# Other layouts for the tokens, the filter taps and the values in the opening stage of a fused state-space, attention and feed-forward block

### What is the reference?

```python
K = 2.0 * real(einsum('hn,hnl->hl', Ct, exp(dtA * l)))     # (256, 1024) filter taps, 64 modes
Xf, Kf = rfft(x, n=2048, axis=1), rfft(K, n=2048, axis=1)
y = irfft(Xf * Kf.T, n=2048, axis=1)[:, :1024]
x = layernorm(x + layernorm(x + y + x * D))
...
attn = softmax(q @ k.T / 4)          # 16 heads of 16, 77 context rows; v = ctx @ Wv.T + bv
out = (attn @ v) @ Wo.T + bo
...
x = layernorm(x + mlp(x) + experts(x))   # gated feed-forward and product-key experts
```

### Which lines change?

Tokens lie in the order (16, 8, 8) on the partitions instead of (8, 8, 16), with the constants permuted to match, so that the reloads of `xS` and `zB` read 16 KB or 8 KB in one piece for each partition. The taps are moved by four transfers from `ktime` to `kQ` within SBUF, and their first stage is 128 products of 32 output rows each in place of 4 of 128 rows by 512 columns; `scr_t` and `scr_k` are gone. `phase` and `growth` lie elsewhere, so that the reload of `xS` no longer waits for `s_power`. The values for attention go out to memory, come back flat and are multiplied by a mask on GpSimd, in place of 44 TensorE instructions and more for the shifts. The order of loads and of steps (`PLACE`) differs.

```diff
-            for dst, n in ((fmat, "fmat"), (fai, "fai"), (wq[:, :, :], "wq"), (wo[:, :, :], "wo"),
-                           (ident[:, :], "ident")):
-                sp.dma_start(dst, t[n]).then_inc(s_mat, 16)
...
+            for dst, n in ((rows[:, :, :], "rows"), (head_mask[:, :], "head_mask"), (value_mask, "value_mask")):
+                sp.dma_start(dst, t[n]).then_inc(s_rows, 16)
+            sp.dma_start(fmat, t["fmat"]).then_inc(s_mat, 16)
             sp.wait_ge(s_xaw, 16 * 2 * NQ)
             sp.wait_ge(s_cm, 4)
+            for h in range(2):
+                sp.dma_start(xS[:, 8 * h:8 * h + 8, :].rearrange("p r n -> p (r n)"),
+                             scr_x[h].rearrange("a b s r n -> (a b s) (r n)")).then_inc(s_xb[h], 16)
+            sp.wait_ge(s_kbz, 1)
+            sp.dma_start(t["scr_v"].rearrange("b h k d -> k (b h) d"),
+                         vaug.rearrange("k b h d -> k (b h) d")).then_inc(s_vw, 16)
             sp.wait_ge(s_power, 2)
-            for q in range(NQ):
-                sp.dma_start(xS[16 * q:16 * q + 16, 0:NSLOT, :],
-                             scr_x[q].rearrange("r s n -> s r n")).then_inc(s_xb, 16)
+            sp.dma_start(ftap, t["ftap"]).then_inc(s_ftap, 16)
+            for dst, n in ((fai, "fai"), (wq[:, :, :], "wq"), (wo[:, :, :], "wo"), (ident[:, :], "ident")):
+                sp.dma_start(dst, t[n]).then_inc(s_late, 16)
...
                 sp.wait_ge(s_kdone, hf + 1)
-                sp.dma_start(scr_t[hf], ktime).then_inc(s_kw[hf], 16)
-                sp.wait_ge(s_kw[hf], 16)
-                taps = scr_t[hf].rearrange("i j n -> (i j) n").rearrange("(c q s) n -> c s q n", c=NC, q=NQ)
                 if hf:
                     sp.wait_ge(s_ka, 4)
-                for c in range(NC):
-                    sp.dma_start(kQ[16 * c:16 * c + 16, :, :], taps[c]).then_inc(s_kq[hf], 16)
-                for h in range(2):
-                    sp.wait_ge(s_kae, 4 * hf + 2 * h + 2)
-                    sp.dma_start(scr_k[hf, :, 8 * h:8 * h + 8].rearrange("q r s n -> (r s) q n"),
-                                 kA[hf][:, h]).then_inc(s_kaw[hf], 16)
-                sp.wait_ge(s_kaw[hf], 16 * 2)
-                for q in range(NQ):
-                    sp.dma_start(kS[hf][16 * q:16 * q + 16, 0:NSLOT, :],
-                                 scr_k[hf, q].rearrange("r s n -> s r n")).then_inc(s_kb[hf], 16)
+                for high in range(QUAD):
+                    sp.dma_start(kQ[HALF * high:HALF * high + HALF, :, :],
+                                 ktime[:, NQ * high:NQ * high + NQ, :]).then_inc(s_kq[hf], 16)
...
-                for i in range(4):
-                    h, qh = divmod(i, 2)
-                    if i >= 2 or hf:
-                        pe.wait_ge(s_kae, 4 * hf + max(i - 1, 0))
-                    mm(bank[6 + i % 2][:, :], fa[:, h, :], kQ[:, 4 * qh:4 * qh + 4, :].rearrange("p a b -> p (a b)"),
-                       start=True, stop=True).then_inc(s_ka, 1)
+                for j in range(QUAD):
+                    for high in range(2):
+                        for low in range(QUAD):
+                            ins = mm(bk[HALF * low:HALF * low + HALF, HC * j:HC * j + HC], ftap[:, QUAD * g + j, high, :],
+                                     kQ[:, QUAD * high + low, :], start=(high == 0), stop=(high == 1),
+                                     skip_group_check=True)
+                ins.then_inc(s_ka, 1)
...
-                    sp.dma_start(zB[16 * rr:16 * rr + 16, hf, h, :, :],
-                                 scr_z[hf, r].rearrange("(q s) n -> s q n", s=NS)).then_inc(s_zr[hf], 16)
+                    sp.dma_start(zB[16 * rr:16 * rr + 16, hf, h, :, :].rearrange("s q n -> s (q n)"),
+                                 scr_z[hf, r].rearrange("(s q) n -> s (q n)", s=NS)).then_inc(s_zr[hf], 16)
```

More of the change, by code:

```diff
@@ L44 @@
 RAD, OCT = 4, 8
+QUAD = 4
 CH = GRP // 2
@@ L65 @@
 NMAT = 4 + 3 * 7
[L74 to L87, removed]
@@ L88 @@
-LAG = {("dve", "score"): 0.096, ("act", "score"): 0.206, ("act", "best"): 0.054, ("dve", "attend"): 0.086,
+PLACE = {"probs": (0.166, 0.2583, 0.4392), "score": (0.273, 0.6332), "attend": (0.592,), "turno": (0.772,),
+         "project": (1.4,), "project_last": (0.934,), "turn1": (-0.087, 0.0423), "query": (0.245, 0.2676),
+         "turn2": (-0.001, 0.0646), "sim": (0.379,), "sim_first": (0.031,), "best": (0.432,), "best_first": (0.207,),
+         "pair": (0.283, 0.3894, 0.7904, 0.7999), "total": (0.847,), "first": (-0.1,), "sums": (-0.805,),
+         "exps": (-0.131,), "late": (-0.027, 0.0073, 0.6994),
+         "conv": (-2.338, -1.7124, -1.4988, -1.4222, -1.3326, -1.295, -1.1774, -0.9658),
+         "ln": (-1.672, -1.4044, 0.3142, 1.2218, 1.937, 2.3685, 3.0296, 3.1372),
+         "ln_steps": (-0.336, -0.234, 0.162, 0.013, 0.361), "sines": (-3.002, -2.884), "tables": (-0.426,),
+         "taps": (0.776,), "x_second": (-0.756, 0.506), "skip": (0.382,), "k_first": (4.951, 0.1, 9.0, 0.065),
+         "simw": (-2.0,), "x_bias": (2.891, 0.086), "values": (2.788,), "diagonal": (-1.627,),
+         "k_second": (5.484, 0.287, 9.065, 0.116), "spectra": (5.6, 0.264, 9.07, 0.1),
+         "inverse": (6.097, 0.357, 9.272, 0.133), "products": (0.0, 1.0, 0.0, 0.996, 0.0, 0.802, -0.084, 0.975),
+         "probs_alone": (0.016, 0.0782, 0.4714), "score_alone": (0.367, 0.6866), "attend_alone": (0.566,),
+         "turno_alone": (0.734,), "project_alone": (0.979,), "dev2": (0.031,), "norm2": (0.093,), "dev3": (0.402,),
+         "norm3": (0.774,)}
@@ L92 @@
        ("pool", "dev1"): 0.053, ("act", "diagonal"): 0.379, ("act", "dev2"): 0.38, ("act", "probs"): 0.035,
-       ("pool", "best"): -0.095, ("dve", "total"): 0.102, ("pool", "pair"): -0.061}
+       ("pool", "best"): -0.307, ("dve", "total"): 0.102, ("pool", "pair"): -0.061, ("dve", "turn1"): -0.01,
+       ("act", "first"): 0.034}
+SCRATCH = (("scr_x", (2, QUAD, 2, NS, 8, B * D)), ("scr_z", (2, NSLOT, P, B * HC)),
+           ("scr_v", (B, HEADS, NKV, HD + 1)))
+FULL_CH = FLAT // P
+STEP_COLS = 3 * (RAD + OCT) + 4
@@ L195, in head @@
     steps += [(PLACE["simw"][0], ("simw", 0)), (PLACE["diagonal"][0], ("diagonal", 0))]
-    steps += [(PLACE["values"][0] + PLACE["values"][1] * n, ("values", n)) for n in range(PCH)]
+    steps.append((PLACE["values"][0], ("values", 0)))
     for g in range(NGRP):
@@ L207, in head @@
         steps.append((HALF_GROUPS * (hf + 1) - 1 + PLACE["skip"][0], ("skip", hf)))
-        steps.append((PLACE["k_first"][hf], ("k_first", hf)))
+        for g in range(4):
+            steps.append((PLACE["k_first"][2 * hf] + PLACE["k_first"][2 * hf + 1] * g, ("k_first", 4 * hf + g)))
         for kind in ("k_second", "spectra", "inverse"):
@@ L242, in fourier_constants @@
     inv = inv.reshape(2, P, P).transpose(1, 0, 2)
-    return [np.ascontiguousarray(a, dtype=np.float32) for a in (fwd.reshape(P, 2, P), inv, fmat, imat)]
+    low, high, within = np.meshgrid(np.arange(QUAD), np.arange(2), np.arange(NS), indexing="ij")
+    fmat = fmat[(NS * (QUAD * high + low) + within).reshape(-1)]
+    within, q = np.meshgrid(np.arange(NS), np.arange(NQ), indexing="ij")
+    imat = imat[:, :, (NS * q + within).reshape(-1)]
+    ftap = np.zeros((P, NSLOT, 2, 2, NS))
+    for high in range(2):
+        ftap[:, :, high, high] = fwd
+    fa = fwd.reshape(P, 2, 8, NS).transpose(0, 1, 3, 2).reshape(P, 2, P)
+    return [np.ascontiguousarray(a, dtype=np.float32) for a in (fa, inv, fmat, imat, ftap.reshape(P, NSLOT, 2, HALF))]
 def mask_constants():
@@ L253, in mask_constants @@
     head_mask[np.arange(P), np.arange(P) // HD] = 1.0
[L254 to L258, removed]
+    value_mask = np.zeros((P, PCH, 3), np.float32)
+    for c in range(PCH):
+        for p in range(min(P, FLAT - P * c)):
+            value_mask[p, c, (P * c + p) // NKV - heads_of(c)[0]] = 1.0
+    radix, octet = np.arange(RAD), np.arange(OCT)
+    powers = np.concatenate([radix, octet, RAD * radix, NS * octet, radix, NC * NS * octet, [-RAD, 1, -NS, NC * NS]])
+    steps = np.tile(powers.astype(np.float32), (P, 1))
+    return [cols, ident, head_mask, value_mask, steps]
 def build(nc, t):
@@ L311, in build @@
         kQ = part("kQ", o_a + 4096, NQ, HC)
-        kS = [part("kS0", o_a + 5120, NSLOT + 2, HC), part("kS1", o_par, NSLOT + 2, HC)]
-        kA = [part("kA0", o_a + 5120, 2, NQ, HC), part("kA1", o_par, 2, NQ, HC)]
+        kS = [part("kS0", o_a + 5120, NSLOT, HC), part("kS1", o_par, NSLOT, HC)]
+        ftap = part("ftap", o_par + 2048, NSLOT, 2, HALF)
         xS = part("xS", o_b, NSLOT + 2, 512)
         shiftn = part("shiftn", o_a + 7936, 4, TILES)
-        cross = [part("cross0", o_u, 2, 2, B, HC), part("cross1", o_tab + 8192, 2, 2, B, HC)]
+        cross = [[part(f"cross{d}{c}", at, 2, B, HC) for c, at in enumerate(starts)] for d, starts in enumerate(
+            ((o_u, o_u + 512), (o_base + 7296, o_a + 7168)))]
         yf = part("yf", o_u + 1024, 2, 2, 2 * HC)
@@ L327, in build @@
```

(146 more changed lines are left out.)

43 lines of the change are left out of this document (24 added, 19 removed).

### What does the profiler show before the change?

One profiled execution on the slowest core, in us unless ns is written; L12 is line 12 of the kernel. 1 busy time (PEld: TensorE's weight loads), 2 busy tenths in 40 slices (PEclk: granted clock), 3 DMA queues, 4 the chain that ended last, 5 costly groups with the idle time before them and its releaser, 6 DMA issues.

```text
span 735.4 us, 8935 instructions
## 1 busy us (share of the span) xinstructions
PE 635.6 (86%) x2724; PEld 425.6 (58%) x2724; DVE 506.9 (69%) x1051; ACT 407.0 (55%) x613; POOL 263.6 (36%) x337
## 2 busy tenths in 40 slices
PE   5698379893849687899999999999999999999996
PEld 2398244581737355554567765567765558654485
DVE  7999937340414578778785787786687877766783
ACT  4852335512113333568875487875487876478660
POOL 0030000075423233554334364334364235445261
PEclk9755579997878755799999999999999999999999
DMA  8909914838990700000000000000000000000000
GB/s 249 353 11 107 112 11 116 159 115 156 118 228 1 285 0 1 0 2 1 0 1 1 0 16 8 7 2 0 1 16 8 8 1 0 8 14 8 0 8 21
DMA packets 31162, 39.67 MB, mean 54 GB/s; under 512 B 3069, under 2 KB 24139, under 8 KB 30091
## 3 DMA queue, kind: packets, MB, share of 16 engines
q1 hardware_dynamic: 26730, 34.91, 22.4%
q10 hardware_dynamic: 4384, 4.20, 1.9%
HBM read 25.47 MB, written 13.63 MB: 53 GB/s over the span
## 4 chain that ended last, share of the span: by engine, by line
PE 61%; DVE 19%; DMA 8%; ACT 5%; issue 4%; SPq 1%; POOL 1%; DVEq 0%; ACTq 0%; POOLq 0%
PE bank L761 19%; PE bank L849 7%; PE bank L854 7%; DMA arena<-scr_x 5%; PE bank L804 3%; PE bank L826 3%; PE bank L783 3%; PE bank L816 3%; PE bank L792 2%; DVE stats L1349 2%; PE bank L648 2%; DVE arena L1440 1%; PE bank L841 1%; PE bank L651 1%; ACT arena L1064 1%
## 5 line engine op out<-in xcount | busy, mean ns | idle before, releaser
L1155 POOL TENSOR_TENSOR arena<-arena 128x1024 f32<-128x1024 f32 x64 | 125.6, 1962 | 157.1 <-ACT arena L1064 156.0
L761 PE MATMUL bank<-arena 128*128 128x512 f32 x384 | 174.5, 596 | 5.9 <-issue 3.6
L761 PEld LDWEIGHTS bank<-arena 128*128 128x128 f32 x384 | 70.0, 190 | 83.6 <-issue 76.6
L1064 ACT ACTIVATE arena<-arena 128x1024 f32<-128x1024 f32 x64 | 73.5, 1149 | 7.5 <-DVE arena L1438 3.2
L1066 ACT ACTIVATE arena<-arena 128x1024 f32<-128x1024 f32 x64 | 73.5, 1149 | 2.1
L1440 DVE SCALAR_TENSOR_TENSOR arena<-arena 128x1024 f32<-128x1024 f32 x48 | 63.8, 1330 | 1.7
L849 PE MATMUL bank<-arena 128*128 128x256 f32 x256 | 58.4, 381 | 2.5 <-DVE tok L1476 1.2
L1330 DVE TENSOR_TENSOR arena<-arena,bank 128x512 f32<-128x512 f32 x36 | 23.1, 684 | 50.4 <-PE bank L651 33.8
L854 PE MATMUL bank<-arena 128*128 128x256 f32 x256 | 57.9, 379 | 0.0
L954 ACT COPY arena<-bank 128x512 f32<-128x512 f32 (+1 forms) x64 | 34.0, 532 | 42.6 <-PE bank L753 30.2
L849 PEld LDWEIGHTS bank<-arena 128*128 128x128 f32 x256 | 47.5, 190 | 10.3 <-issue 3.3
(11 more groups left out here) (182 smaller groups left out, 1221.3 us busy)
## 6 DMA issues: line engine op xcount, KB each, us to landing
scr_x<-arena SPq DMA_DIRECT2D x16, 256.0 KB, 8.0
arena<-scr_x SPq DMA_DIRECT2D x8, 512.0 KB, 21.7
arena<-scr_z SPq DMA_DIRECT2D x32, 128.0 KB, 7.4
scr_z<-arena ACTq DMA_DIRECT2D x14, 256.0 KB, 4.1
tok<-in_x SPq DMA_DIRECT2D x8, 256.0 KB, 5.9
scr_k<-arena SPq DMA_DIRECT2D x4, 512.0 KB, 4.0
arena<-scr_k SPq DMA_DIRECT2D x16, 128.0 KB, 5.7
out<-tok SPq DMA_DIRECT2D x16, 128.0 KB, 1.7
```

The costliest lines, as they stand in the source:

```text
L761: ins = mm(bk[:, :], w[:, k, P * m:P * m + P], src[:, k, :], start=(k == 0), stop=(k == KC - 1))
L1064: fn(ebuf[m % 2], sxb[m % 2], ACT.Prelu, bias=negt[:, n % 2, h:h + 1], alpha=FAR).then_inc(s_ranked, 1)
L1155: tt(sxb[m % 2], sim[:, n % 2, h, 0:XR].unsqueeze(2).broadcast_to((P, XR, NKEYS)), sim[:, n % 2, FH + h, :].unsqueeze(1).broadcast_to((P, ...
```

### How fast was the old version?

| what | value |
|---|---|
| three runs | 733.1, 738.47, 738.25 us |
| the profiled execution, its own time | 737.21 us |
| its span | 735.4 us |
| TensorE busy | 635.6 us (86%) |
| VectorE busy | 506.9 us (69%) |
| ScalarE busy | 407.0 us (55%) |
| GpSimd busy | 263.6 us (36%) |
| busy TensorE in 200 to 220 us | 10.06 of 20 us, granted clock 0.83 |
| busy TensorE in 320 to 735 us | 399.56 of 415 us, granted clock 1.00 |

### Did it help?

Change in run time: -3.3%.

The changed kernel takes 711.25 us (median of four runs, 709.0 to 716.18) against 737.32 us; the ratio is 0.9666, 95% interval 0.9599 to 0.9732. That is 26 us, where 44 were forecast. The profiled execution is the longest of its four, 716.18 us with a span of 714.3, so its trace carries some 5 us that the median does not.

What follows compares the result with a forecast made beforehand. VectorE's table multiplies were to bound the opening stage, ending at 116.4 us; spectra 5, then 2.2, 5, 4, 8, 24 and 10 bring conv to 174.6 against 220.6, 46 less; with 2 us added for later loads, 694 us, range 678 to 716.

Steps and rivals of the forecast that it cites:

- The reload stalls TensorE, and through it VectorE's tables: Opening stage before the change: TensorE stands at x_second 36.5 us until xS has landed; VectorE, behind it, idles 12.1 us.
- Then the tables bound the stage, 48 multiplies of 1.26 us from 55.9, ending with four spectra at 121: Opening stage: VectorE's multiplies run 55.9 to 116.4 us; four first-half spectra ahead of the last group add an estimated 5.
- Taps product, eviction, skip term and move, 11 us: Second half's taps after the tables: product 2.2 us, eviction and skip term 5, move within SBUF 4.
- First stage 8 us, because the 32-row products overlap, then 24 for the nine frequency groups: Taps' first stage: 128 products four at a time, 7.4 us instead of 29.6; then nine groups as before, 24 us.
- The rival, 748 us by products that don't overlap: Taps' first stage: products cost 59 us over both halves, not 7.4, eating the gain; slower by over 1% had chance 0.03.
- The trip of the last z, 10 us: End of the opening stage, after the nine frequency groups: the last z's trip takes 10 us before conv.
- The rest shifts with it, plus 2 us for loads that come later: From conv on: the rest shifts by the opening stage's 46 us; later loads, such as the values' rows, add 2 us.
- the forecast's 174.6: End of the opening stage: the forecast time in us at which conv can start, against 220.6 before.

### Why was the prediction right on the side and too large in size?

The forecast was 694 us with a range of 678 to 716; 711.25 us was measured. The main cause of the gain is two changes in series, both measured with the taps' chain in its old order: with the tokens' reload brought forward and spread over all partitions (and the products that need it moved with it) the kernel went from 746.6 to 728.1 us (18.5), and with the filter taps kept out of device memory from 728.1 to 711.1 us (17.0). Together they give 35.5 us. They start from a kernel that is 10 us slower than the one before: with both undone, what else the change holds costs 10 us there, all of it ahead of the second half's last skip term (GpSimd's one-row addition behind which the half's taps leave).

The gain was smaller than forecast mainly because GpSimd's new work slows VectorE's table multiplies. With its 16 bias additions moved behind the tables, the changed kernel takes 701.8 us, 9 less. That is another path than that of the 10 us, and the two figures are not to be added or set against each other.

Point by point:

- *The reload stalls TensorE, and through it VectorE's tables.* Right: put back alone in the changed kernel, the late reload cost 17.7 us (729.0), and the last skip term came 20 us later.
- *Then the tables bound the stage, 48 multiplies of 1.26 us from 55.9, ending with four spectra at 121.* This is the step that failed. The multiplies began at 54.3 and ended at 135.5 us. Taken apart: a start 1.6 earlier, 42 multiplies in 64.5 us where 52.9 were reckoned (+11.5), four spectra in 8.4 instead of 5 (+3.4), the last six +0.8. I read the multiply's length in a stretch in which GpSimd was idle and took it over into a kernel that puts some 42 us of GpSimd work there (by its own stretched times). The diff showed it: the bias additions moved from step 9.0 to 2.9, a mask over the values was added, and the head mask now waits until the powers are built, because `growth` lies in its buffer (it starts at 54.5 us, and at 36.9 before). The two masks stretched the first nine multiplies by 4.9 us, the additions seventeen others by 6.7. The price could be read before the change as well: 2.12 us in place of 1.22 for a VectorE product beside the head mask. With GpSimd nearly idle the last multiply started at 121.5 instead of 134.3 us.
- *Taps product, eviction, skip term and move, 11 us.* 18.6 in the trace (135.5 to 154.2): TensorE had the first half's inverses ahead of the last taps product, and TensorE started 7.3 us after the first of the four transfers was issued. The slowest transfer of the taps took 5.4 us to land, where the median is 2.7; the first reads of z shared the queue, which was not tested as the cause.
- *First stage 8 us, because the 32-row products overlap, then 24 for the nine frequency groups.* The overlap is right: 256 instructions in 7.17 us at one stretch with the taps' trips put back, where one after another would be 29.6. The rival, 748 us by products that don't overlap, is dead. In the trace of the changed kernel the two together took 37.1 us instead of 32, with TensorE's granted clock down to 0.53 in 165 to 171 us; with the additions moved they took 31.4 (148.4 to 179.8), at a clock of 1.00.
- *The trip of the last z, 10 us.* 9.15.
- *The rest shifts with it, plus 2 us for loads that come later.* Right as to the shift: 513.9 against 514.8 us from `conv` to the end. Nothing of the 2 us shows.

The sum of these: 14.1 + 4.1 (to the skip term) + 3.3 (move) + 5.1 - 0.85 is 25.8, and the forecast's 174.6 + 25.8 is the 200.4 us of the trace. That execution took 716.2 us where the median is 711.25; whether the 5.1 us of the first stage and the groups are in the median too is not known.

The reload sets when the last tables are done, and the trips set what follows, so each undone alone costs 17 to 18 us (728.1 and 729.0 against 711.25). Before and after alone would have misled: the second half's last skip term stands at the same 146 us in both, as if the reload had brought nothing, because GpSimd's work and the spectra ahead of the last tables used up what it gave: the additions moved away bring it to 140.7 us, the old order to 133.8. What the order of steps does was tested too: with the old one the taps are ready 12.6 us earlier and TensorE takes them no earlier than at 152.3 us (154.2 in the changed kernel's trace), and the time is 711.1 us.

The Trainium skill, "SBUF — State Buffer", section "Who interferes with whom", says that a VectorE instruction with two inputs in SBUF contends with a GpSimd instruction that reads SBUF, since the second input comes through the read interface they share. The trace agrees: 1.23 us alone, 1.63 beside the additions. The page says that the later one blocks fully until the other ends. For the multiply the traces show less: it grows by 0.4 us, about half of a lone addition (0.73 us), while the addition grows from 0.73 to 1.60. With the masks cut to a few columns, four GpSimd products of 8 columns took 4.86 us beside the tables, about one multiply each, and the multiplies stayed at 1.23.

What stays open: in the kernel with reload and trips undone, the trace puts the 10 us on the first half's taps: their skip term stands on GpSimd behind the value mask and six additions, at 116.0 us in place of 108.9, and their first stage starts 6.9 us later and takes 4.9 longer. The two were not run apart, and a part of the reload's 18.5 us is that the early reload takes this GpSimd work out of the way. Whether the reload's gain comes from its earlier issue or from its faster transfer was not tried apart either, and what the new ways of the values and of z bring alone was not run. (In the kernel before, the shifts of the values are 100 TensorE instructions, 43.8 to 65.3 us, and not 44.)

### What carries over to other kernels?

When a change moves work of an idle engine, look at who runs beside its new place: here 12 us of forecast gain went to multiplies stretched by GpSimd, and moving 16 small additions made the kernel 9 us faster. Look for the price in the trace of before, where the same two engines may already meet. When a reload and a later round trip lie in series on one path, test each undone alone and both together; one at a time tells only that each matters. And a transfer to few partitions in small pieces deserves a second look before its bytes do.

### What did the runs show of the hardware?

The reload's rate was the surprise. Windows of before and of the changed kernel during the reload (stretch, then busy time of PE, PEld, DVE, ACT, POOL, then granted clock, DMA share, GB/s):

```profile
62.00:94.00 32.00, 14.39 (x112) 13.53 (x112) 30.85 (x26) 9.93 (x34) 0.00 (x0) 0.55 1.04 110
```

```profile
29.00:45.00 16.00, 6.60 (x24) 3.67 (x24) 14.66 (x36) 15.27 (x14) 0.00 (x0) 0.57 1.00 381
```

In both stretches the DMA engines are busy all the time, yet they move 110 GB/s with 16 partitions to a transfer and pieces of 2 KB, and 381 with all 128 partitions and pieces of 16 KB (the second stretch also holds the load of `fmat`). From first issue to last landing the reload takes 39.8 us before and 16.9 in the changed kernel. Full DMA busyness is not full DMA speed. The runs don't divide this between width and piece size. The Trainium skill, "SBUF — State Buffer", section "Door 1: The DMA port swizzle", says that the rate hangs on how many of SBUF's 16 ports the partitions reach; by its table 16 neighbouring partitions reach 4, and it lists 104 GB/s for partitions 0 to 15. The 110 measured here are near that, and the measured ratio, 3.5, is near the 4 which the ports make; since the piece size changed too, this agrees with the page without showing it.

Products of 32 output rows that go to four different groups of output rows in turn take a quarter of the time, as four side by side would: 256 instructions of 128 columns in 7.17 us, 28 ns each, where in the kernel before 8 instructions of 512 columns took 3.70 us, which is 116 ns for 128 columns, both at a granted clock of 1.00.
